# Two attention layers of a decoder: outputs computed transposed, with v as the stationary operand in column tiles

### What is the reference?

```python
# layer 0
attn = jnp.einsum('bnqd,bnkd->bnqk', q, k) * 64 ** -0.5
attn = jax.nn.softmax(attn, axis=-1)
o = jnp.einsum('bnqk,bnkd->bnqd', attn, v)
o = o.transpose(0, 2, 1, 3).reshape(x.shape[0], x.shape[1], 16 * 64)
y = o @ w_proj + b_proj + x                      # then layer normalisation
...
# layer 1, self attention: k and v have two null rows ahead
sim = jnp.einsum('bhid,bhjd->bhij', q, k) * 8.0  # q, k of unit length
sim = sim + slopes * bias                        # and causal masking
attn = jax.nn.softmax(sim, axis=-1)
out = jnp.einsum('bhij,bhjd->bhid', attn, v)
return out.transpose(0, 2, 1, 3).reshape(b, n, h * dh) @ Wout
...
# layer 1, cross attention: 16 heads of width 8
attn = jnp.einsum('bhqd,bhkd->bhqk', q, k) * 8 ** -0.5
attn = jax.nn.softmax(jnp.clip(attn, -10000.0, 10000.0), axis=-1)
x = jnp.einsum('bhqk,bhkd->bqhd', attn, v).reshape(B, Nq, Cq)
return x @ Wo + bo
```

### What does the change do?

In both layers the operands of the outputs change places: v of a head (128x64) is stationary, the transposed probabilities of the head (128 columns) are moving, and the two heads of a pair write the PSUM partitions 0 to 63 and 64 to 127 of the same columns. The outputs thus come out as features x tokens, are copied straight to `oT`, and the transposes of `o` are gone. The inverse row sums are now applied to the probabilities ahead of their transposes, by GpSimd, in four multiplications of 128x512 for each sequence and layer. In the cross attention the values of each head stand in a window of 32 columns that is zero elsewhere; four heads with the windows of one column tile add up in PSUM, in four column tiles, and the inverse row sums are spread to 128x128 by VectorE, transposed by TensorE and multiplied with the result. The maxima are negated in their reduction; the scale of layer 0 is put into `a_wk` once, that of the cross attention into the query mask. Banks and the orders of all engines are set anew. Core of the diff:

```diff
-        x_kT, x_v = sb("x_kT", 128, UNROLL, T), sb("x_v", 128, UNROLL, D)
+        x_kT, x_vw = sb("x_kT", 128, UNROLL, T), sb("x_vw", 128, UNROLL, 4, 4, 32)
         x_q = o[:, 1, 0:4 * T].rearrange("p (a t) -> p a t", a=4)
-        x_o, x_oT = o[:, 1, 4 * T:4 * T + D], o[:, 1, 4 * T + D:5 * T + D]
+        x_r, x_oT = o[:, 1, 4 * T:5 * T], o[:, 1, 5 * T:6 * T]
...
-        A_ORDER = [(4, "O1", -1), (0, "xT", 1), (5, "OT0", -1), (2, "tT", 0), (3, "cT", 1), (0, "qk0", 1),
-                   (7, "OT1", -1), (4, "S10", 0), (2, "S11", 0), (5, "Y", -1), (6, "v0", 0), (7, "P00", 0),
-                   (1, "P01", 0), (5, "C", -4), (0, "qk2", 1), (7, "tnr", -1), (3, "qk3", 1), (1, "qk1", 1), (5, "x2T", -2),
+        A_ORDER = [(4, "O1", -1), (0, "xT", 1), (2, "tT", 0), (3, "cT", 1), (0, "qk0", 1),
+                   (4, "S10", 0), (2, "S11", 0), (5, "Y", -1), (6, "v0", 0), (5, "C", -4), (0, "qk2", 1), (7, "P00", 0),
+                   (1, "P01", 0), (3, "qk3", 1), (7, "tnr", -1), (1, "qk1", 1), (5, "x2T", -2),
...
@@ -602,6 +602,7 @@
                 nc.gpsimd.memset(list_base[:, e:e + 1], float(e * LIST + T - 1))
                 for k in range(2):
                     nc.gpsimd.memset(next_row[:, k, e:e + 1], float((2 * e + 1) * B * T - k))
...
+            def a_normalise_probs(s, g, par):
+
+                pool.wait_ge(a_inv_ready[g], s.times(2, par + 1))
+                heads = probs[:, g, par * 4:par * 4 + 4, 0:T]
+                nc.gpsimd.tensor_tensor(heads, heads, inv_sum[:, g, par * 4:par * 4 + 4].unsqueeze(2).broadcast_to([128, 4, T]),
+                                        ALU.mult).then_inc(a_probs_ready[g], 1)
+
...
             def a_half(h):
                 a_biases(h(0))
+                a_normalise_probs(h(0), 0, 0)
                 a_rsqrt(h(-2), BACK)
+                a_normalise_probs(h(0), 0, 1)
                 a_rsqrt(h(-1), FRONT)
+                a_keep(h(-2))
+                a_normalise_probs(h(0), 1, 0)
                 a_rsqrt(h(-1), MIDDLE)
+                a_normalise_probs(h(0), 1, 1)
                 ctx_norm(h(0))
                 x1_norm_of_v(h(-1))
-                a_keep(h(-2))
                 a_spread_rows(h(-4))
 
...
+            def normalise_probs(s, g):
+
+                pool.wait_ge(inv_sum_ready[g], s.times(1, 1))
+                for par in range(2):
+                    heads = probs[:, g, par * 4:par * 4 + 4, NNULL:]
+                    nc.gpsimd.tensor_tensor(heads, heads, inv_sum[:, g, par * 4:par * 4 + 4].unsqueeze(2).broadcast_to([128, 4, T]),
+                                            ALU.mult).then_inc(normed_probs_ready[g], 1)
+
...
             def d_half(h):
                 pick(h(3))
                 d_rsqrt(h(3), MIXED)
                 d_rsqrt(h(-1), MIDDLE)
+                normalise_probs(h(0), 0)
                 d_rsqrt(h(-2), BACK)
                 d_rsqrt(h(2), FRONT)
                 qk_rsqrt(h(1))
+                normalise_probs(h(0), 1)
                 unit_length(h(1), 1)
...
             def a_maxima(s, g, par):
 
                 b = read(dve, AQ, f"S{g}{par}", s)
-                nc.vector.tensor_reduce(top[:, g, par * 4:par * 4 + 4], b[:, :].rearrange("p (j k) -> p j k", j=4),
-                                        AX.X, ALU.max).then_inc(top_ready[g], 1)
-
-            def a_neg_top(s, g):
-                dve.wait_ge(top_ready[g], s.times(2, 2))
-                nc.vector.tensor_scalar(neg_top[:, g, :], top[:, g, :], -HD ** -0.5, None, ALU.mult).then_inc(neg_top_ready[g], 1)
+                nc.vector.tensor_reduce(neg_top[:, g, par * 4:par * 4 + 4], b[:, :].rearrange("p (j k) -> p j k", j=4),
+                                        AX.X, ALU.max, negate=True).then_inc(neg_top_ready[g], 1)
 
             def a_p_copy(s, g):
                 copy(AQ, f"P{g}1", s, pT[:, g, 1, :], lambda b: b[:, :])
 
-            def a_outputs(s, g):
-
-                for par in range(2):
-                    taken(dve, AQ, f"S{g}{par}", s)
-                links_inv[g](dve, s, nc.vector.reciprocal(inv_sum[:, g, :], row_sum[:, g, :]))
-                b = read(dve, AQ, f"O{g}", s)
-                done = nc.vector.tensor_tensor(
-                    o[:, 0, g * BANK:(g + 1) * BANK].rearrange("p (j a d) -> p j a d", j=4, a=2),
-                    b[:, :].rearrange("p (j a d) -> p j a d", j=4, a=2),
-                    inv_sum[:, g, :].rearrange("p (a j) -> p j a", a=2).unsqueeze(3).broadcast_to([128, 4, 2, HD]),
-                    ALU.mult)
-                drained(AQ, f"O{g}", done)
+            def a_inverse(s, g, par):
+
+                taken(dve, AQ, f"S{g}{par}", s)
+                nc.vector.reciprocal(inv_sum[:, g, par * 4:par * 4 + 4], row_sum[:, g, par * 4:par * 4 + 4]).then_inc(a_inv_ready[g], 1)
 
             def a_o_copy(s):
-                copy(AQ, "OT1", s, oT[:, 0, 4:8, :], lambda b: b[:, :].rearrange("p (c t) -> p c t", c=4))
+                copy(AQ, "O1", s, oT[:, 0, 4:8, :], lambda b: b[:, :].rearrange("p (c t) -> p c t", c=4))
 
...
             def a_half(h):
+                a_maxima(h(0), 0, 0)
+                a_choose(h(-3), 0)
+                a_maxima(h(0), 0, 1)
+                a_choose(h(-3), 1)
+                a_o_copy(h(-1))
+                cosine_norms(h(-2))
+                a_choose(h(-3), 2)
+                a_inverse(h(0), 0, 0)
                 cosines(h(-2))
-                a_choose(h(-3), 0)
-                a_outputs(h(-1), 1)
-                a_choose(h(-3), 1)
-                a_maxima(h(0), 0, 0)
-                a_o_copy(h(-1))
-                a_maxima(h(0), 0, 1)
-                a_choose(h(-3), 2)
-                a_neg_top(h(0), 0)
                 a_choose(h(-3), 3)
                 a_maxima(h(0), 1, 0)
                 a_choose(h(-3), 4)
+                a_inverse(h(0), 0, 1)
                 a_maxima(h(0), 1, 1)
...
             done.then_inc(alibi_scaled, 1)
+            dve.wait_ge(a_weights, 16 * 4)
+            nc.vector.tensor_scalar(a_wk[:], a_wk[:], HD ** -0.5, None, ALU.mult).then_inc(wk_scaled, 1)
             dve.wait_ge(c_weights, 16 * 8)
...
             def x_values(s):
                 b = read(dve, DQ, "vx", s)
-                drained(DQ, "vx", nc.vector.tensor_tensor(x_v[:, s.parity, :], b[:, 0:D], x_bv[:], ALU.add))
+                first = x_vw[:, s.parity, 0, 0, 0:XHD]
+                windows = bass.AP(tensor=first.tensor, offset=first.offset, ap=[list(first.ap[0]), [4 * 32, 4], [32 + XHD, 4], [1, XHD]])
+                drained(DQ, "vx", nc.vector.tensor_tensor(windows, b[:, 0:D].rearrange("p (j a d) -> p j a d", j=4, a=4),
+                                                          x_bv[:].rearrange("p (j a d) -> p j a d", j=4, a=4), ALU.add))
...
@@ -1456,17 +1475,11 @@
                 for par in range(2):
                     taken(dve, DQ, f"S{g}{par}", s)
                 dve.wait_ge(null_sims_ready, s.times(1, 1))
-                nc.vector.tensor_reduce(top[:, g, :], sims[:, g, :, :], AX.X, ALU.max).then_inc(d_top_ready[g], 1)
-
-            def negate(s, unit):
-
-                scale = 1.0 if unit < 2 else XHD ** -0.5
-                dve.wait_ge(d_top_ready[unit], s.times(1, 1))
-                nc.vector.tensor_scalar(neg_top[:, unit, :], top[:, unit, :], -scale, None, ALU.mult).then_inc(d_neg_top_ready[unit], 1)
+                nc.vector.tensor_reduce(neg_top[:, g, :], sims[:, g, :, :], AX.X, ALU.max, negate=True).then_inc(d_neg_top_ready[g], 1)
 
             def clipped(s, g, par):
 
-                limit = 10000.0 / XHD ** -0.5
+                limit = 10000.0
                 b = read(dve, DQ, f"X{g}{par}", s)
                 drained(DQ, f"X{g}{par}", nc.vector.tensor_scalar(
                     sims[:, g, par * 4:par * 4 + 4, NNULL:], b[:, :].rearrange("p (j k) -> p j k", j=4), limit, -limit, ALU.min, ALU.max))
...
-            def outputs(s, g):
+            def inverse(s, g):
 
                 dve.wait_ge(d_probs_ready[g], s.times(1, 1))
                 nc.vector.reciprocal(inv_sum[:, g, :], row_sum[:, g, :]).then_inc(inv_sum_ready[g], 1)
-                dve.wait_ge(inv_sum_ready[g], s.times(1, 1))
-                b = read(dve, DQ, f"O{g}", s)
-                done = nc.vector.tensor_tensor(
-                    o[:, 0, g * BANK:(g + 1) * BANK].rearrange("p (j a d) -> p j a d", j=4, a=2),
-                    b[:, :].rearrange("p (j a d) -> p j a d", j=4, a=2),
-                    inv_sum[:, g, :].rearrange("p (a j) -> p j a", a=2).unsqueeze(3).broadcast_to([128, 4, 2, HD]),
-                    ALU.mult)
-                drained(DQ, f"O{g}", done)
-
-            def x_outputs(s):
+
+            def o_copy(s):
+                copy(DQ, "O0", s, oT[:, 0, 0:4, :], lambda b: b[:, :].rearrange("p (c t) -> p c t", c=4))
+
+            def x_inverse(s):
 
                 for unit in (2, 3):
                     dve.wait_ge(d_probs_ready[unit], s.times(1, 1))
```

(162 more changed lines are left out.)

57 lines of the change are left out of this document (27 added, 30 removed), and 10 rows, old and new, of the table D_ORDER.

### Where does the old version spend its time?

One profiled execution on the slowest core, in us unless ns is written; L12 is line 12 of the kernel. 1 busy time (PEld: TensorE's weight loads), 2 busy tenths in 40 slices (PEclk: granted clock), 3 DMA queues, 4 the chain that ended last, 5 costly groups with the idle time before them and its releaser, 6 DMA issues.

```text
span 2062.8 us, 48788 instructions
## 1 busy us (share of the span) xinstructions
PE 1837.2 (89%) x14101; PEld 1522.8 (74%) x14102; DVE 1552.1 (75%) x4995; ACT 1233.3 (60%) x4663; POOL 934.0 (45%) x1664
## 2 busy tenths in 40 slices
PE   3999999999998468999999999999999999689980
PEld 2888888888887346788888888888888888556660
DVE  1677777777777326998898898898898898456667
ACT  2666666666564125787787787787787787222220
POOL 1133333333333234465565565565565453246661
PEclk9999999999998678999999999999999999589995
DMA  6200000000000114000000000000000000011114
GB/s 203 49 9 15 15 10 15 14 10 14 15 10 9 46 29 133 10 14 12 14 12 11 14 13 11 14 14 10 14 15 9 14 8 4 21 40 50 49 46 122
DMA packets 76615, 58.56 MB, mean 28 GB/s; under 512 B 20928, under 2 KB 68192, under 8 KB 76256
## 3 DMA queue, kind: packets, MB, share of 16 engines
q1 hardware_dynamic: 55280, 33.11, 5.8%
q0 software_dynamic: 8448, 17.35, 3.6%
q10 hardware_dynamic: 12784, 6.94, 1.1%
HBM read 35.83 MB, written 19.44 MB: 27 GB/s over the span
## 4 chain that ended last, share of the span: by engine, by line
PE 50%; DVE 6%; issue 3%; ACT 1%; DMA 1%; POOL 0%; DVEq 0%; ACTq 0%; POOLq 0%; SPq 0%
PE bank L1809 13%; PE bank L2034 9%; PE bank L2124 6%; PE bank L2077 5%; PE bank L2233 3%; PE bank L2109 3%; PE bank L2245 3%; PE bank L2091 3%; PE bank L2055 2%; PE bank L1933 1%; PE bank L2135 1%; PE bank L2027 1%; PE bank L2092 1%; DVE a_wp L1414 1%; DVE a_wk L1414 1%
## 5 line engine op out<-in xcount | busy, mean ns | idle before, releaser
L952 ACT ACTIVATE probs<-probs,neg_top 128x130 f32<-128x130 f32 (+1 forms) x1024 | 397.4, 400 | 4.5 <-DVE neg_top L1465 4.2
L1809 PE MATMUL bank<-ident,probs 128*128 128x128 f32 x1624 | 237.8, 280 | 36.7 <-issue 18.6
L1809 PEld LDWEIGHTS bank<-ident,probs 128*128 128x128 f32 x1624 | 193.7, 147 | 76.3 <-issue 65.5
L952 ACT ACTIVATION_READ_ACCUMULATOR probs<-probs,neg_top 128x1 f32 x1024 | 203.3, 199 | 0.0
L847 ACT ACTIVATE probs<-bank,neg_top 128x128 f32<-128x128 f32 x512 | 181.7, 386 | 35.5 <-DVE neg_top L1101 35.5
L1079 DVE COPY pT<-bank 128x512 f32<-128x512 f32 (+2 forms) x272 | 155.1, 571 | 58.7 <-PE bank L1809 57.2
L706 POOL TENSOR_TENSOR r_norm<-norm,minus_half 128x32 f32<-128x32 f32 x32 | 173.9, 5435 | 30.0 <-DVE norm L1408 30.0
L684 POOL TENSOR_TENSOR d_var_eps<-d_mean_var,eps 128x1 f32<-128x1 f32 x128 | 24.2, 189 | 330.4 <-DVE d_mean_var L1366 330.4
L835 ACT ACTIVATE pT<-bank 128x512 f32<-128x512 f32 x192 | 114.5, 596 | 89.5 <-PE bank L1809 88.1
L1809 PE MATMUL bank<-ident,o 128*128 128x128 f32 x832 | 138.4, 285 | 19.5 <-issue 15.2
L1809 PEld LDWEIGHTS bank<-ident,o 128*128 128x128 f32 x832 | 100.2, 144 | 74.1 <-issue 49.6
(11 more groups left out here) (340 smaller groups left out, 5216.4 us busy)
## 6 DMA issues: line engine op xcount, KB each, us to landing
f_w<-in_L_ffn_W SPq DMA_DIRECT2D x32, 256.0 KB, 5.3
probs<-lists SPq DMA_DIRECT2D x72, 64.5 KB, 1.8
f_w<-results_of ACTq DMA_DIRECT2D x16, 256.0 KB, 3.8
ctx_in<-in_ctx SPq DMA_DIRECT2D x64, 48.0 KB, 1.7
xin<-in_x SPq DMA_DIRECT2D x32, 64.0 KB, 1.8
rows_in<-t_b SPq DMA_DIRECT2D x1, 2048.0 KB, 13.0
xin<-X SPq DMA_DIRECT2D x32, 64.0 KB, 1.9
t_b<-in_L_ffn_b SPq DMA_DIRECT2D x1, 2048.0 KB, 10.5
```

Source lines behind the costliest of these rows:

```text
L952: done = nc.scalar.activation(probs[:, unit % 2, k, first:], sims[:, unit % 2, k, first:], ACT.Exp, scale=scale, bias=neg_top[:, unit, k:k ...
L1809: return nc.tensor.transpose(out, src, ident[0:k, 0:k])
```

### How fast was the old version?

| | |
|---|---|
| median of 3 runs | 2062.12 us (2060.05 to 2068.14) |
| the profiled execution's own time | 2064.61 us |
| its span in the trace | 2062.8 us |
| busy in the span: PE, PEld, DVE, ACT, POOL | 89%, 74%, 75%, 60%, 45% |
| mean granted TensorE clock | 0.925 |
| stretch 150 to 500 us (layer 0 attention) | 18 sequences, 19.4 us each |
| stretch 850 to 1600 us (layer 1 attention) | 24.5 sequences, 30.6 us each |

### What happened to the run time?

The kernel now needs 6.4% more time.

The changed kernel takes 2197.18 us (2185.15 to 2202.13, four runs), the kernel before, on the same chips, 2064.12 us (2060.05 to 2068.14, four runs). The ratio is 1.0636, with a 95% interval of 1.0587 to 1.0685: about 133 us slower. The spans of the two profiled executions are 2062.8 and 2194.8 us, and their mean granted clocks 0.925 and 0.876.

A forecast was written before the change was run, and what follows sets the result against it. TensorE was taken to set the pace in both attention pipelines, with VectorE close behind in layer 1. Savings of 64 us in layer 0 and 90 in layer 1, less some 14 for waits, make 140: 1922 us, range 1865 to 2000.

The forecast's parts named there:

- new waits behind GpSimd: Both layers: GpSimd now stands between the exponentials and the transposes; some 14 us in all were taken off the saving.
- TensorE's saving, by column tiles: Both layers: outputs of eight heads fall from 1.90 to 1.18 us; cross outputs save 1.4, perhaps 2.5 us a sequence.
- The step that failed: TensorE's shorter work counted as time: 32 x 2.0 us in layer 0, 32 x 2.8 in layer 1, less some 14 us.
- VectorE close behind in layer 1: Layer 1: VectorE falls from 27.5 to about 25.5 us a sequence, TensorE wants 26 to 27; together they end near 27.7.
- GpSimd's multiplications room: GpSimd, each layer: four multiplications add 4.2 us to 7.3 us in layer 0 and 17.5 in layer 1; there is room.
- The strongest rival named: Column tiles do not overlap; the longer queue adds 1.5 us per half step against 0.9 saved: about 2090 us; slower 0.08.

### Why the change made the kernel slower, and where the prediction failed

The forecast was 1922 us, from 2062.12. TensorE was to save 2.3 us in each step of layer 0 and 3.7 to 4.8 us in each step of layer 1; 2.0 and 2.8 us of this were counted as time, 154 us in 32 steps, less 14 us in all for new waits behind GpSimd. The kernel took 2197.18 us instead.

**Main cause.** In layer 0 the change moved the cosine product on VectorE from the front of its half step to behind two maxima, a copy and an inverse of the row sums, which waits for exponentials on ScalarE. The product frees the PSUM bank of the next context transpose, so TensorE stood idle 2.76 us in nearly every one of the 32 steps, and then ran six microseconds at half clock. With the cosines alone put back to the front the kernel took 2112.52 us: 85 us less, of the 133 that were lost. GpSimd's multiplications of the probabilities are the second cause: with those of layer 0 cut to one column of each head, the other columns left unnormalised, it took 2130.07 us, 67 us less, and with those of layer 1 cut, 2135.74 us, 61 us less. With all three it took 2027.55 us, 36 us faster than the kernel before in the same run. The three gains overlap: they sum to 213 us singly and came to 170 together. Cutting a multiplication takes away both GpSimd's own time and what it does to VectorE beside it; these runs do not part the two in full.

**TensorE's saving, by column tiles: right.** The prediction priced eight heads in column tiles at 1.18 us, like the scores in row tiles, and the trace shows 1.09. The cross outputs fell from two blocks of 1.9 us to one of 1.08 us, a saving of 2.7 us where 1.4 to 2.5 were forecast. The Trainium skill (TensorEngine Tiling (Array Packing), Key Properties) says that different tiles can load and multiply in parallel; the trace agrees, as the sixteen instructions of eight heads in pairs of tiles take the 1.09 us of eight whole ones (the transposes of the probabilities). In layer 0 TensorE's own work is 23.89 - 4.06 (two waits) - 2.96 (lower clock) = 16.9 us in a step, against 19.4 before; 17.1 was forecast.

**The step that failed: the saving on TensorE was taken as a saving of time, with 14 us for new waits and nothing for the clock.** With the 154 us of saving that were counted, that term would have had to be some 287 us to give the 133 us that were lost. In layer 0 the two waits of 2.76 and 1.30 us alone make 130 us in 32 steps, and the clock behind them 2.96 x 32 = 95 us; from this goes the 2.5 us that TensorE did save in each step, 80 us, which leaves about 145, and 126 were measured in that pipeline, whose first steps are shorter (14.3 to 22.7 us in the first four). In layer 1 the waits of TensorE for biased scores, the null probabilities and smaller things came to 91 us in 600 us, or 4.7 us in a step, against 0.7 before. TensorE's own work fell from 29.9 to about 26 us in a step, within the 26 to 27 that were forecast, so the waits took all that it saved: the pipeline took 961.3 us against 949.0. The engine orders were in the diff; following what each moved piece of VectorE frees, and what now stands ahead of it, would have shown the bank of the context transpose.

**The clock was left out.** The forecast priced layer 0 as if the clock stayed at 1.00, as it was before; it was 0.86. Filling the wait with 2.4 us of useless matmuls gave 2116.85 us, 80 us less than the changed kernel, by keeping the clock at 1.00. So more than half of the loss would not have been there if TensorE had been kept busy in the wait.

**VectorE close behind in layer 1: right in kind, wrong in size.** VectorE was to fall from 27.5 to 25.5 us in a step, and the step to 27.7. It was busy 527.53 of 600 us, about 27 us in a step of 30.6 to 31.0. Part of the work that was taken away came back as longer operations beside GpSimd: x_bias 1.009 instead of 0.293 us, and `a_wk<-a_wk` 0.918 instead of 0.680. The multiplications cause the first, which fell to 0.313 us without them; the second rose to 1.086 without them. The forecast gave GpSimd's multiplications room by GpSimd's busy time only, 4.2 us in a step, and did not ask what they do to VectorE beside them.

**The strongest rival named** was that column tiles don't overlap, and that a longer queue through exponentials, VectorE, GpSimd and TensorE adds 1.5 us to each half step. It had the right side for the wrong reason: the tiles do overlap, and what TensorE waited for most in layer 0 was not the probabilities at the end of that queue but a bank that VectorE freed late. In layer 1 its waits for the multiplied probabilities were 4.8 of 91 us. (Its own terms, 0.6 us in 64 half steps, give 2100 and not 2090 us.)

**What stays open.** The first pair of multiplications in layer 1 costs more than the 0.7 us by which x_bias is stretched: with both pairs cut about 0.7 us less waiting and 0.9 us less busy time were seen in a step, the latter with the clock at 0.96 instead of 0.94; with the second pair alone cut the kernel took 2191.53 us, within the spread of the changed kernel. Also open is which order would give layer 0 its 16.9 us: with the cosines in front and GpSimd's work cut, its step was still 19.2 us, with 1.5 us of waiting for the bank that the copy of oT drains.

### What carries over to other kernels?

When a busy engine gets shorter in a pipeline of fixed orders, go through every piece that another engine does later than before, and ask which PSUM bank or buffer it frees. Here a product of 0.26 us that was put behind a few other pieces cost 85 us. The wait of 2.8 us on TensorE cost as much again by the clock, so a gain on TensorE is worth only what the other engines can follow without leaving it idle. Work given to an engine with time to spare is not free where it runs beside VectorE: price it by the VectorE pieces it overlaps too, and expect the gains of single repairs to overlap.

### What did the runs show of the hardware?

Beside GpSimd's multiplications of 128x512 (1.04 us), VectorE's operations of 128x128 on SBUF took 0.98, 1.009 and 1.056 us instead of 0.346, 0.293 and 0.292; even an operation of 128x8 (`masked<-score_p`) took 0.648 us on average instead of 0.217, and with the multiplications of both layers cut and the cosines in front again 0.218. Maxima and copies of 128x512 from PSUM kept their 0.68 us beside them. In all five pairs between 303 and 329 us of layer 0 the stretched operation of VectorE ended within 0.15 us after GpSimd's multiplication, so the cost was what was left of the multiplication and not a factor.

Useless matmuls in a wait of TensorE made the kernel 80 us faster, by the clock alone. The same wait of 2.77 us did not always lower the clock: with the multiplications of layer 0 cut to one column, the clock stayed at 1.00 behind it in one step of three, and those steps took 20.3 us instead of 21.8 to 22.8.
